# Loading the stacked queries and keys of the first two head groups inside the projection stage

## The edit

`q` and `k` of the stacks are allocated ahead of both stages and kept through them, with their semaphores. In the first stage SyncE issues group 0 of batch 0 after the last store of block 4, and group 1 after that of block 5, each behind a wait for the query and key stores of blocks 0 and 1. The attention leaves these two out for batch 0; its loop is turned so that the loads of batch b + 1 follow the tiles of batch b, in the same order as before.

```diff
+class Stacks:
+    def __init__(self, nc, ctx):
+        shape = [STACKED * HD0, HEADS0, SEQ]
+        self.q = ctx.enter_context(nc.sbuf_tensor("st_q", shape, BF16))
+        self.k = ctx.enter_context(nc.sbuf_tensor("st_k", shape, BF16))
+        self.kq_in = [nc.alloc_semaphore(name=f"st_kq_in{g}") for g in range(GROUPS)]
+
+    def load(self, e, scr, bi, g):
+        now, heads = bass.ds(bi * SEQ, SEQ), slice(g * GROUP, (g + 1) * GROUP)
+        for dst, name, part in ((self.q, "qP", Q_PART), (self.k, "kP", K_PART)):
+            for slot in range(STACKED):
+                src = scr[name][part[slot]].rearrange("(h d) n -> d h n", d=HD0)
+                e.dma_start(dst[slot * HD0:(slot + 1) * HD0, heads, :], src[:, heads, now]).then_inc(self.kq_in[g], 16)
+
+EARLY = (0, 1)
...
@@ project0, SyncE, at the end of block i
                 e.wait_ge(proj_out, NP * i + NP)
                 e.dma_start(scr["kcT"][:, now], kcT[:]).then_inc(kc_stored, 16)
+                for g in EARLY:
+                    if i == 4 + g:
+                        e.wait_ge(q_stored, 16 * PARTS * 2)
+                        e.wait_ge(k_stored, 16 * PARTS * 2)
+                        stacks.load(e, scr, 0, g)
...
@@ attend, SyncE
-            with e.Fori(0, BATCH) as bi:
-                load_stacks(bi, 0)
-                load_stacks(bi, 1)
+            def start(bi, early):
+                for g in range(2):
+                    if g not in early:
+                        load_stacks(bi, g)
                 load_q2(bi * QT, 0)
                 load_stacks(bi, 2)
...
+            def tiles(bi):
                 with e.Fori(1, QT) as t:
...
+            start(0, EARLY)
+            with e.Fori(0, BATCH - 1) as bi:
+                tiles(bi)
+                start(bi + 1, ())
+            tiles(BATCH - 1)
```

More of the change, by code:

```diff
@@ L154, in __call__, with project0 @@
         self.eng.wait_ge(self.sem, self.n)
-def project0(nc, I, scr, ident, rs2):
+STACKED = 2 * PARTS
+Q_PART = (0, 0, 1, 1, 0, 2)
+K_PART = (0, 1, 0, 1, 2, 0)
+class Stacks:
[11 more added lines that the diff above has]
+EARLY = (0, 1)
+def project0(nc, I, scr, ident, rs2, stacks):
     with Stage(nc, "pj") as s:
@@ L449, in _, with attend @@
                 r.then_inc(proj, 1)
-def attend(nc, scr, ident, rs2):
+def attend(nc, scr, ident, rs2, stacks):
     with Stage(nc, "at") as s:
+        s.sems.extend(stacks.kq_in)
+        q, k, kq_in = stacks.q, stacks.k, stacks.kq_in
         BLKU = GROUP + 1
@@ L464, in attend @@
         WIDE = P // GROUP
-        SLOTS = 2 * PARTS
-        KQ = SLOTS * HD0
         R, RT = 5, 10
[L468 to L471, removed]
         v = s.sb("v", [P, QT, DIM + HD0])
@@ L488, in attend @@
         pO = s.ps("pO", [P, 2, BANK])
-        kq_in = [s.sem(f"kq_in{g}") for g in range(GROUPS)]
         kc_in, v_in = s.sem("kc_in"), s.sem("v_in")
@@ L550, in load_stacks @@
             def load_stacks(bi, g):
-                now, heads = bass.ds(bi * SEQ, SEQ), slice(g * GROUP, (g + 1) * GROUP)
                 e.wait_ge(scored, bi * BU + BLKU * g + GROUP)
                 e.sem_inc(passed, 1)
[L554 to L558, removed]
+                stacks.load(e, scr, bi, g)
             def load_q2(t, g):
@@ L599, in scores @@
                     if u % BLKU == 0:
-                        e.wait_ge(kq_in[blk], 16 * 2 * SLOTS * (bi + 1))
+                        e.wait_ge(kq_in[blk], 16 * 2 * STACKED * (bi + 1))
                     if u == GROUP:
@@ L2007, in build @@
         ident, rs2 = sb(ctx, "ident", [P, P]), sb(ctx, "rs2", [P, TILES])
-        project0(nc, I, scr, ident, rs2)
-        attend(nc, scr, ident, rs2)
+        with ExitStack() as first:
+            stacks = Stacks(nc, first)
+            project0(nc, I, scr, ident, rs2, stacks)
+            attend(nc, scr, ident, rs2, stacks)
         G = {"pos": sb(ctx, "pos", [P, 2, TILES], U32), "py0": sb(ctx, "py0", [P, 2, TILES], U32),
```

## What the kernel has to compute

```python
q = (x @ Wq + bq).reshape(b, s, h, hd).transpose(0, 2, 1, 3)   # k, v alike
scores = jnp.einsum('bhqd,bhkd->bhqk', q, k) / np.sqrt(hd)
vals, idx = jax.lax.top_k(scores, FACTOR)                      # FACTOR = 16
sparse = zeros.at[rows, idx].set(vals)                         # the rest is 0
attn = jax.nn.softmax(sparse, axis=-1)
out = jnp.einsum('bhqk,bhkd->bhqd', attn, v)
...
Q = (nx @ Wq.T)...; Kc = nx @ Wkc.T; Vc = nx @ Wvc.T
attn = jax.nn.softmax(jnp.einsum('bhsd,btd->bhst', Q, Kc) * scale, axis=-1)
```

## The kernel as it stood

| | |
|---|---|
| Time, median of 3 (lowest to highest) | 3786.42 us (3783.51 to 3789.72) |
| Profiled execution: its own time, its span | 3787.65 us, 3785.9 us |
| Mean granted clock of TensorE | 0.875 |
| Busy: TensorE, VectorE, ScalarE, GpSimd | 3084.0 (81%), 2921.8 (77%), 2400.8 (63%), 2517.4 us (66%) |
| Loads of `q` and `k` stacks | 96 each, 128 KB each |
| DMA over the span | 278.79 MB, mean 74 GB/s |

### Its profile

One profiled execution on the slowest core, in us unless ns is written; L12 is line 12 of the kernel. 1 busy time (PEld: TensorE's weight loads), 2 busy tenths in 40 slices (PEclk: granted clock), 3 DMA queues, 4 the chain that ended last, 5 costly groups with the idle time before them and its releaser, 6 DMA issues. The chain is left out here.

```text
span 3785.9 us, 79371 instructions
## 1 busy us (share of the span) xinstructions
PE 3084.0 (81%) x22624; PEld 2083.2 (55%) x22625; DVE 2921.8 (77%) x5191; ACT 2400.8 (63%) x4110; POOL 2517.4 (66%) x1422
## 2 busy tenths in 40 slices
PE   8668887887887787778888888777989957699899
PEld 5445554555554455545555555555767734588566
DVE  5489999999999999999999999984643345455444
ACT  3278887888888888888888888873434423122211
POOL 3378988898888988889888888874620056700221
PEclk9878888888888878888888888986999978899999
DMA  6730010420001231000240100104522255522332
GB/s 215 182 68 24 21 37 22 73 59 22 24 22 37 53 63 38 21 25 26 49 75 24 37 22 24 35 7 166 183 90 82 76 197 197 183 67 67 127 118 89
DMA packets 233445, 278.79 MB, mean 74 GB/s; under 512 B 29012, under 2 KB 198740, under 8 KB 232788
## 3 DMA queue, kind: packets, MB, share of 16 engines
q1 hardware_dynamic: 202866, 214.31, 19.7%
q0 software_dynamic: 16384, 48.25, 3.7%
q10 hardware_dynamic: 13794, 11.43, 0.9%
HBM read 136.03 MB, written 137.89 MB: 72 GB/s over the span
## 5 line engine op out<-in xcount | busy, mean ns | idle before, releaser
L808 POOL TENSOR_SCALAR at_w<-at_sb,at_m 128x784 f32<-128x784 f32 x512 | 1148.0, 2242 | 244.8 <-DVE at_m L768 231.0
L622 PE MATMUL at_pT<-ident,at_w 128*128 128x128 f32 x5120 | 843.0, 317 | 324.4 <-ACT at_wT L707 298.0
L622 PEld LDWEIGHTS at_pT<-ident,at_w 128*128 128x128 f32 x5120 | 667.2, 161 | 732.6 <-ACT at_wT L707 528.7
L811 POOL TENSOR_TENSOR at_w<-at_w,at_sb 128x784 f32<-128x784 f32 x512 | 949.7, 1855 | 42.7
L685 ACT ACTIVATE at_sb<-at_pS 128x1024 f32<-128x1024 f32 x640 | 672.0, 1050 | 328.2 <-PE at_pS L610 202.9
L707 ACT ACTIVATE at_wT<-at_pT 128x512 f32<-128x512 f32 x1280 | 706.2, 620 | 3.0 <-PE at_pT L622 2.8
L768 DVE MAX8 at_m<-at_cut 128x8 f32<-128x1024 f32 x512 | 628.8, 1228 | 46.7 <-DVE at_cut L763 3.9
L743 DVE MAX8 at_m<-at_sb 128x8 f32<-128x1024 f32 x512 | 620.4, 1212 | 47.8 <-ACT at_sb L685 30.9
L696 ACT ACTIVATE at_w<-at_w,at_negm 128x1024 f32<-128x1024 f32 x512 | 598.5, 1169 | 58.8 <-POOLq L803 29.0
L763 DVE MATCH_REPLACE8 at_cut<-at_m,at_sb 128x1024 f32<-128x1024 f32 x512 | 618.7, 1208 | 0.5 <-issue 0.5
L612 PE MATMUL at_pS<-at_k,at_q 96*128 96x512 bf16 x1024 | 346.2, 423 | 57.0 <-issue 37.2
(11 more groups left out here) (264 smaller groups left out, 3890.4 us busy)
## 6 DMA issues: line engine op xcount, KB each, us to landing
scr_xs<-at_zero SPq DMA_DIRECT2D x28, 1408.0 KB, 6.1
e_xb<-scr_xs SPq DMA_DIRECT2D x144, 128.0 KB, 2.0
scr_ys<-e_yb SPq DMA_DIRECT2D x144, 128.0 KB, 1.7
at_q<-scr_qP SPq DMA_DIRECT2D x96, 128.0 KB, 4.7
at_k<-scr_kP SPq DMA_DIRECT2D x96, 128.0 KB, 7.0
scr_o<-at_o ACTq DMA_DIRECT2D x64, 128.0 KB, 1.8
rt_o<-scr_o SPq DMA_DIRECT2D x16, 512.0 KB, 4.7
e_raw<-in_e_w POOLq DMA_DIRECT2D x16, 512.0 KB, 5.0
```

What stands on the lines that cost most here:

```text
L622: m = e.transpose(pT[:, j, (c % 4) * P:(c % 4 + 1) * P], w[:, u % R, c * P:(c + 1) * P], ident[:])
L808: e.tensor_scalar(w[:, z, CUT:], sb[:, z, CUT:], m8[:, z, TOPK - 1:TOPK], None, ALU.is_ge).then_inc(pmask, 1)
L811: e.tensor_tensor(w[:, z, CUT:], w[:, z, CUT:], sb[:, z, CUT:], ALU.mult).then_inc(pmask, 1)
```

## Expected

The first stage was taken as bound by TensorE, the attention's start by loads queued ahead of the compressed keys. 3786.4 - 25 (earlier fifth unit) + 3 (first stage) = 3764 us, 8 in 10 between 3756 and 3775.

## Timing with the edit

New time over old: 0.9941, so faster.

The time went from 3786.42 us to 3762.87 us (5 runs each, 3758.35 to 3770.58 after). The ratio is 0.9941, 95% interval 0.993 to 0.9951: 18.6 to 26.5 us less.

What follows compares the result with a forecast made beforehand.

Steps and rivals of the forecast that it cites:

- What bounds the attention's start: Attention's start: VectorE does four units, then idles 10.78 us until 206.50, as the fifth needs keys queued behind three groups.
- The gain of 25 us: Attention's start: two groups leave the queue, so VectorE's fifth unit runs near 181.5 instead of 206.5, 25 us off the path.
- Four units end near 181.5, after the keys, so its fifth unit runs near 181.5: Attention's start: keys land near 178, VectorE starts near 165, and its four units set the fifth's start, near 181.5.
- The cost of 3 us in the first stage: First stage: 24 us of early transfers leave a backlog, the last block's input lands late; priced at 3 us.
- The sum: Whole kernel: 3786.4 - 25 + 3 = 3764 us.
- The way to the other side: First stage: late stores hold up splits feeding TensorE, all 24 us join its path; about 3790 us; slower given 0.02.

## Afterwards

### Why the prediction was right, and where its terms were off

The main cause of the measured 23.55 us (3786.42 to 3762.87 us, ratio 0.9941, interval 0.993 to 0.9951) is that two of the three head groups left the queue ahead of the compressed keys where the attention starts. VectorE's fifth unit there is the first one that needs these keys, and it runs 22.6 us earlier, counted from the first stage's last store. Putting the early loads back into the attention, with all else of the change kept, gave 3786.25 us, ratio 1.000.

- **What bounds the attention's start.** The prediction said that the first four units wait for group 0's load, and the fifth for the keys behind three groups. This held for the kernel before. Counted from the first stage's last store, loading group 0 alone early moved the keys forward by 11.0 us, and loading group 1 early too by another 11.6 us; that is one group of 12 loads each time, against the 12 us assumed. With group 1 still in the attention's queue half of the gain was left (3775.2 us). Issuing the keys ahead of group 1, with nothing loaded early, took away the 10.8 us of idle time and gave the same half (3775.06 us). The Trainium skill, in DMA: Bandwidth & Descriptors, section "Two DMAs through the same engine are not ordered", says that within one queue of one engine descriptors start in order; the trace agrees, as the keys shift by 11.0 and 11.6 us with each group of transfers taken from ahead of them.
- **The gain of 25 us.** The way was right and the size 2.4 us too large: 22.6 us. The term that was mis-sized is "Four units end near 181.5, after the keys, so its fifth unit runs near 181.5". It took VectorE's own four units for what comes last. But between the keys' landing and VectorE stand their scoring on TensorE, 3.78 us at a granted clock of 0.50, and ScalarE's copy, 1.02 us. That is 4.98 us from 177.68 to 182.66, and it was 4.99 us in the kernel before. So the keys came last still, and VectorE idled 1.84 us for them. The fifth unit moved by as much as the keys did, 22.6 us, and not by the 24.4 us that VectorE's own four units would have allowed. The other 0.6 us are VectorE's first unit, which came 0.8 us later behind the first stage's end than assumed (7.4 instead of 6.6 us), less some rounding of the four units.
- **The cost of 3 us in the first stage.** This step failed; it measured nothing. The prediction expected a backlog of transfers, 6 and then 11 us, ahead of the last blocks' stores, and 3 us left at the end. From the last store ahead of the early loads to the last one of the stage it took 52.90 us before and after. With the two groups loaded both early and again in the attention it was 52.90 us too, and the time was 0.9996 (0.9987 to 1.0005) of that before. A backlog was there: the DMA share was 1.08 and 1.09 from 110 to 146 us. In the changed kernel VectorE waited 2.2 us for the last input, then 8.0 us for a query store where it had idled 6.94 us anyway, and GpSimd 12.2 us for a key store in place of an idle time of 10.7 us. The engines were late by 2.3, 1.1 and 1.5 us. VectorE's next waits shrank by that: two for ScalarE from 1.56 to 0.27 and from 1.33 to 0.29 us, and later the one for TensorE ahead of the last values from 2.2 to 1.13 us. GpSimd's lateness moved only the key stores of the last block, and not the stage's last store. TensorE kept 19.49 of 20 us. The transfers also took less than assumed. With both groups early and loaded again, the DMA shares of the stretches 100 to 120, 120 to 140 and 140 to 163 us rose from 0.68, 0.65 and 0.51 to 0.93, 1.06 and 0.78, which is 5.0 + 8.2 + 6.2 = 19 us of DMA time and not 24. In the changed kernel the share fell to 0.50 from 146 to 149 us, so the DMA engines had idle time again by the time the last block's stores began at 148.12 us.
- **The sum.** 3764 us was forecast and 3762.87 measured. That it came this close is luck in part, since the two errors, 2.4 us too much gain and 3 us too much cost, nearly cancel. The median can't tell terms of this size apart: the executions after spread over 12 us.
- **The way to the other side.** The prediction's rival was that late stores hold up the splits (the parting of queries and keys into three bf16 parts on VectorE and GpSimd) and through them TensorE. Stores did hold them up in the changed kernel, as the waits of 8.0 and 12.2 us show, but made the splits late by only 1.1 and 1.5 us, and TensorE didn't wait for it. How late the early loads may be issued before that ends wasn't tried.

### What to carry to other kernels

When a stage starts behind a queue of loads, write down in which order the pacing engine needs them, and look at the first unit that needs the last of them, not at the first unit: moving one load (512 KB of keys) forward past two groups was worth as much here (12.2 us of the median) as loading a whole group early (12.0 us). Idle DMA time of a stage whose pace another engine sets could take the next stage's loads free of cost here, since the waits that they lengthened ended in idle time of engines off that stage's path; read those waits one by one, for the DMA share alone says too little. And from a landing to the engine that sets the pace, count what lies between, at the granted clock of that stretch.

### What the runs showed of the hardware

- The stack loads alone moved 131 GB/s at a DMA share of 0.95 (163 to 180 us before the change), while the same loads beside the first stage's stores moved 290 GB/s together at a share of 1.08. A busy share near 1 is thus no statement of bytes: beside other transfers, the two groups added 19 us of DMA time, while alone in the queue ahead of the keys they held these up by 22.6 us.
- The first matmul group on the compressed keys took 3.78 us at a granted clock of 0.50, after TensorE had idled 11.27 us; with group 0 alone early, one of the same kind took 1.98 us at 225.04 us, at a granted clock of 1.00. These are the two levels, 1.2 and 2.4 GHz.
